# A graph layer on one Trainium2 core: 16 gathers of rows of P replaced by row loads that SyncE issues

## The chip, the cores and the metric

The kernel runs on one core of a Trainium2 chip. The metric is the device time of one execution in microseconds. A core has TensorE (PE), VectorE (DVE), ScalarE (ACT), GpSimd (POOL) and SyncE (SP), each with its own stream of instructions, and 16 DMA engines that they share. Engines wait for one another by semaphores only.

## What is computed

12500 nodes with 64 features, 200000 edges sorted by their target `dst`:

```python
h = jnp.maximum(_layernorm(x, axis=-1), 0.0)
e = jnp.concatenate([h[src], h[dst]], axis=1)            # edge by edge
m = jax.nn.relu(e @ W1 + b1) @ W2 + b2
s = jax.ops.segment_sum(m, dst, num_segments=n_nodes)
cnt = jax.ops.segment_sum(ones, dst, num_segments=n_nodes)
out = x + s / jnp.maximum(cnt, 1.0)[:, None]
```

## The kernel before, in words

A first stage computes for every node P = h @ (upper half of W1) and Q = h @ (lower half) + b1 and writes both as tables of 512-byte rows to HBM (`p_table`, `q_table`). An edge then needs relu(P[src] + Q[dst]).

Edges are cut into chunks of 128, four chunks to a quad, two quads to a couple. The loop over couples m = 0 to 182 is what the text calls rounds. The first 26 quads are treated apart, as a dense product (below). For a couple m:

- POOL gathers its rows of P, `gather` (L632): one indirect DMA for each chunk of 128 edges, with the row numbers in a column of `src_e` (L645). They land in `g`, a ring of 28 quads (14 couples). Before every fourth quad POOL waits on `u_psum` (L643), so that it runs at most so many quads ahead of the sums as `ahead` says (28 at first, 8 in the last third).
- SyncE loads a broadcast row of target numbers for every two couples (`load_rows`, L526, L529) and a window of 128 rows of Q for a group of quads (`load_window`, L520, L524). The window's address comes from a register; `first_nodes` (L431, L433) loads 8 such numbers at once from SBUF for every 4 couples.
- TensorE spreads the window of Q over the edges (`spread_q`), VectorE adds the rows of P (`add_rows`, L1062, L1068), ScalarE takes the relu (`relu`, L783), TensorE sums by target (`sum_edges`, which counts `u_psum`).

Beside this runs the dense product for the first 59 nodes' edges. In rounds 3 to 45 a tally of source numbers is made (5 tallies a round) and stored by SyncE (`store_tallies`). From round 52 (`PRODUCT_ROUND`) to round 176, VectorE makes 5 or 6 products a round (`product_of`, L1123, L1128). For each of them SyncE loads a tally row, broadcast to 128 partitions, into one of 6 buffers (`load_tallies`, L552, L557); load i waits for product i - 6.

The order on SyncE is written out in `fast` (L575) and `dense` (L561): in round m the row load (m even), the windows, then the tally loads for round m - 2. SyncE runs in order; a wait holds everything behind it. `load_rows` waits for a spread of round m - 3, `load_tallies` for a product.

VectorE's `add_rows(m)` waits for a count of the slot's semaphore, which `rows_landed` (L426) works out:

```python
dve.wait_ge(gathered[slot(Q0 + 2 * m) // 2], rows_landed(m))
```

Of the kernel before, what the change touches and what calls it, by code (L numbers as in the profile page):

```python
# [8 lines left out]
I32 = mybir.dt.int32  # L9
# [5 lines left out]
NODES, FEAT, HID, EDGES = 12500, 64, 128, 200000  # L15
# [16 lines left out]
QE = 512  # L32
# [4 lines left out]
QT = -(-QUADS // 128)  # L37
RAW, RAW_A = 10, 6
SLOTS, RING = 36, 28
# [10 lines left out]
COUPLES = -(-(QUADS - Q0) // 2)  # L50
# [16 lines left out]
def couple(m):  # L67
    return range(Q0 + 2 * m, min(Q0 + 2 * m + 2, QUADS))


def couple_of(n):
    return (n - Q0) // 2
# [89 lines left out]
PRODUCT_ROUND = tally_round(len(TALLIES) - 1) + 7  # L162
# [18 lines left out]
    return SPAN if k < SPANS - 1 else TAIL  # L181


MEAN_AT_OF = [BLOCK_END[k] + 2 for k in MEAN_BLOCK]
MEAN_AT_OF[0] = PRODUCT_LAST + 4
while MEAN_AT_OF[0] in MEAN_AT_OF[1:]:
# [9 lines left out]
def gnn_kernel(nc, x, src, dst, W1, b1, W2, b2, out):  # L196
    p_table = nc.dram_tensor("p_table", [NODES, HID], F32).ap()
# [5 lines left out]
    with ctx:  # L203
        def sb(name, shape, dt=F32):
            return ctx.enter_context(nc.sbuf_tensor(name, shape, dt))

        def sem(name):
            return ctx.enter_context(nc.semaphore(name))
# [49 lines left out]
        real = sb("real", [128, QE])  # L258
# [2 lines left out]
        widest = sb("widest", [1, 1], I32)  # L261
        shift = sb("shift", [128, MOST])
        base = sb("base", [128, QT * 128])
        base_i = sb("base_i", [1, QT * 128], I32)
        idx_raw = sb("idx_raw", [128, 4 * RAW], I32)
        src_e = sb("src_e", [128, QT * 512], I32)
        rel_e = sb("rel_e", [128, QT * 512])
# [5 lines left out]
        g = sb("g", [128, SLOTS, 4 * HID])  # L273
# [11 lines left out]
        def above_ring(at, words, dt):  # L285
# [75 lines left out]
                "tally_staged tally_out")  # L361
        p_rows_in, turned_done, product_done, edges_psum, added_done, v_dense_psum, dense_added, dense_range = sems(
            "p_rows_in turned_done product_done edges_psum added_done v_dense_psum dense_added dense_range")
        tally_in = [sem(f"tally_in{k}") for k in range(BUFFERS)]
        o_psum, most_done, inverse_done, mean_done, out_done = sems("o_psum most_done inverse_done mean_done out_done")

# [28 lines left out]
        def chunks_of(n):  # L395
            return CHUNKS - 4 * n if n == QUADS - 1 else 4
# [14 lines left out]
        def slot(n):  # L411
            return (n - Q0) % RING
# [5 lines left out]
        def chunks_in(m):  # L418
            return sum(chunks_of(n) for n in couple(m))

        def rows_of_p(m):

            k = slot(Q0 + 2 * m)
            return g[:, k:k + 2, :].rearrange("p k c -> p (k c)")[:, 0:HID * chunks_in(m)]

        def rows_landed(m):  # L426

            rounds, k = divmod(m, RING // 2)
            return 128 * (rounds - (2 * k < RAW)) + 16 * chunks_in(m)

        def first_nodes(eng, n):  # L431

# [38 lines left out]
        def _(sp):  # L471
# [80 lines left out]
            def load_tallies(i, k, d):  # L552
                if i >= BUFFERS:
# [4 lines left out]
                             tally_table[row:row + digits, :].rearrange("(o a) b -> o (a b)", o=1)  # L558
                             .to_broadcast([128, 512 * digits])).then_inc(tally_in[i % BUFFERS], 16)

            def dense(m):  # L561
                if m == TALLY_ROUND - 3:
                    sp.dma_start(q_dense, q_table[0:DENSE, :]).then_inc(q_dense_in, 16)
                for i in range(DGROUPS):
                    if m == tally_round(TALLY_LAST[i]) + 6:
                        store_tallies(i)
                if m == PRODUCT_ROUND:
                    load_p_rows(0)
                for k, d in products_in(m - 2):
                    load_tallies(DENSE * k + d, k, d)  # L570
                for k in range(1, SPANS):
                    if m == SPAN_FIRST[k - 1] + 4:
                        load_p_rows(k)

            def fast():  # L575
                stores = 0
                sp.wait_ge(rel_out, 16)
                for m in range(COUPLES):
                    if m % 2 == 0:
                        load_rows(m // 2)  # L580
                    for n in couple(m):
                        if (n - Q0) % 8 == 0:
                            firsts = first_nodes(sp, n)
                        if n == GROUPS[GROUP[n]][0]:
                            load_window(GROUP[n], firsts[(n - Q0) % 8])
                    dense(m)
                    if m == MEAN_AT[STORES[stores][0] - 1] + 7:
                        store_means(stores)
                        stores += 1
                while stores < len(STORES):  # L590
                    store_means(stores)
                    stores += 1
# [15 lines left out]
        @block.gpsimd  # L608
        def _(pool):
            nc.gpsimd.memset(ident[:, :], 0.0).then_inc(idents, 1)  # L610
            pool.wait_ge(idents, 1)
            nc.gpsimd.affine_select(out=ident[:, :], in_=ident[:, :], compare_op=ALU.not_equal, fill=1.0,
                                    base=0, pattern=[[-1, 128]], channel_multiplier=1).then_inc(idents, 1)
            nc.gpsimd.iota(columns[:, :], pattern=[[1, WIN]], base=0, channel_multiplier=0,
                           allow_small_or_imprecise_dtypes=True).then_inc(consts, 1)
            nc.gpsimd.iota(rows_f[:, :], pattern=[[0, 1]], base=0, channel_multiplier=1,
                           allow_small_or_imprecise_dtypes=True).then_inc(consts, 1)
            nc.gpsimd.iota(shift[:, :], pattern=[[WIN, MOST]], base=0, channel_multiplier=0,
                           allow_small_or_imprecise_dtypes=True).then_inc(consts, 1)
# [12 lines left out]
            def gather(n):  # L632
                r = n - Q0
                if r == RAW or n % 128 == 0:
                    pool.wait_ge(src_table, n // 128 + 1)
                if r == RAW_SLOT:
                    pool.wait_ge(raw_psum, RAW // 2)
                if r == HT_SLOT:
                    pool.wait_ge(q_psum, UNITS)
                if r >= RING and r % 4 == 0:  # L640

                    ahead = max(AHEAD_LEAST, RING - 4 * ((r - RING) // AHEAD_STEP))
                    pool.wait_ge(u_psum, (r - ahead) // 2 + 2)  # L643
                for j in range(chunks_of(n)):
                    nc.gpsimd.indirect_dma_start(  # L645
                        out=g[:, slot(n), j * HID:(j + 1) * HID], out_offset=None, in_=p_table,
                        in_offset=bass.IndirectOffsetOnAxis(ap=src_e[:, 4 * n + j:4 * n + j + 1], axis=0))\
                        .then_inc(gathered[slot(n) // 2], 16)

            def fast():  # L650
                for n in range(Q0 + RING, QUADS):
                    gather(n)

            def general():
                first_rows_in(pool)
                pool.wait_ge(src_table, QT)

                for n in range(QUADS):
                    pool.wait_ge(rows_used, n + 1)
                    for j in range(4):  # L660
                        nc.gpsimd.indirect_dma_start(
                            out=g[:, 0, j * HID:(j + 1) * HID], out_offset=None, in_=p_table,
                            in_offset=bass.IndirectOffsetOnAxis(ap=src_e[:, 4 * n + j:4 * n + j + 1], axis=0))\
                            .then_inc(rows_in, 16)

            for n in range(Q0 + RAW, Q0 + RING):
                gather(n)
            if_one_window(pool, fast, general)
# [186 lines left out]
        def _(dve):  # L855
# [125 lines left out]
            first = Q0  # L981
            nc.vector.memset(base[:, 0:Q0], 0.0).then_inc(base_done, 1)
            for k, (to, size) in enumerate(GROUP_SIZES):
# [6 lines left out]
                first = to  # L990
# [35 lines left out]
            dve.wait_ge(worst_done_i, 1)  # L1026
            nc.vector.tensor_reduce(widest[:, :], worst_i[:, 0:QUADS], AX.X, ALU.max).then_inc(widest_done, 1)
            nc.vector.tensor_copy(spans_i[:, :], bank[1][0:1, :]).then_inc(span_done_i, 1)
            nc.vector.tensor_copy(base_i[:, :], base[0:1, :]).then_inc(windows, 1)
            for t in range(QT):  # L1030
                dve.wait_ge(dst_psum, t + 1)
                w = base[:, 128 * t:128 * (t + 1)].rearrange("e (o q) -> e o q", o=1)
# [29 lines left out]
            def add_rows(m):  # L1062
                dve.wait_ge(zq_done, m + 1)
                if 2 * m < RAW:
                    dve.wait_ge(raw_p_done, 2 * m + 2)
                else:
                    dve.wait_ge(gathered[slot(Q0 + 2 * m) // 2], rows_landed(m))
                nc.vector.tensor_tensor(rows_of_p(m), z[:, 0:HID * chunks_in(m)], rows_of_p(m), ALU.add)\  # L1068
                    .then_inc(z_done, 1)

# [450 lines left out]
```

## Time and profile before

| | |
|---|---|
| time, median of 3 runs | 1858.81 us (1855.78 to 1859.71) |
| profiled execution | 1856.12 us, span 1854.3 us |
| busy: PE, DVE, ACT, POOL | 67%, 78%, 68%, 74% |
| granted TensorE clock, mean | 0.839 |
| instructions | 25270 |
| HBM read, written | 360.00 MB, 18.13 MB |

The span is the time from the first to the last instruction of the profiled execution; the time of the execution holds 1.8 us more. Busy shares are averages over stages with different limits, and POOL's spans are rough: between two gathers it stands for a short time that the profile calls "issue". SyncE's instructions (register steps, register loads, DMA issues) do not count as busy, so it has no share here; what it does is read from its queue's timeline.

### The profile page before, as it was taken

What the parts mean: (1) busy time and instruction counts of PE and PEld (TensorE: products, weight loads), DVE (VectorE), ACT (ScalarE), POOL (GpSimd) and SP (SyncE); (2) the same over time, 40 slices, a digit from 0 to 9 for tenths busy, and PEclk for the clock granted to TensorE, in tenths of its full rate; (3) what the DMA queues carried; (4) which work ended last, traced back from release to release, by engine and by line L of the source; (5) the groups of instructions that cost most, each with busy time, mean ns of one, the idle gap of its engine ahead of it and who ended that gap; (6) DMA issues with size and microseconds to landing.
All of it is one profiled execution on the core that took longest, in us unless ns stands there. A gap on an engine that the chain in (4) does not pass through costs nothing.

```text
span 1854.3 us, 25270 instructions
## 1 busy us (share of the span) xinstructions
PE 1238.8 (67%) x7515; PEld 1039.3 (56%) x7516; DVE 1451.3 (78%) x2820; ACT 1254.5 (68%) x2500; POOL 1380.9 (74%) x1468
## 2 busy tenths in 40 slices
PE   4868888667566666566576666576576666666776
PEld 3757666556455555455565555465565554555555
DVE  9678777545338888888888888988988888989852
ACT  3239999767346676767666767767767767777665
POOL 7677777777777777777777777777777777777774
PEclk9879999888877788878877878878878888888788
DMA  8743333323348888878888888888888888888872
GB/s 193 217 142 116 95 98 109 83 82 95 102 127 247 236 252 245 252 239 251 248 242 244 246 254 254 248 242 247 249 258 241 256 251 258 257 251 242 241 212 74
DMA packets 242153, 379.97 MB, mean 205 GB/s; under 512 B 43148, under 2 KB 115486, under 8 KB 242010
## 3 DMA queue, kind: packets, MB, share of 16 engines
q1 hardware_dynamic: 194757, 283.66, 50.0%
q0 software_dynamic: 46688, 94.40, 20.7%
q8 instruction: 62, 1.02, 0.2%
q14 instruction: 82, 0.66, 0.1%
q10 hardware_dynamic: 564, 0.23, 0.1%
HBM read 360.00 MB, written 18.13 MB: 204 GB/s over the span
## 4 chain that ended last, share of the span: by engine, by line
POOL 69%; issue 23%; DVE 3%; DMA 2%; PE 2%; ACTq 0%; ACT 0%; DVEq 0%; SPq 0%; POOLq 0%
POOL g L645 69%; DMA g<-tally_table 1%; DVE rows_b L907 1%; DMA g<-p_table,src_e 1%; DVE g L1128 1%; DVE norms L891 1%; PE bank L1363 1%; PE z L1244 0%; PE bank L1392 0%; PE bank L1244 0%; PE bank L1370 0%; DMA p_table<-g 0%; PE bank L1381 0%; DVE g L1068 0%; PE z L1350 0%
## 5 line engine op out<-in xcount | busy, mean ns | idle before, releaser
L645 POOL DMA_INDIRECT g<-p_table,src_e x1419 | 1341.5, 945 | 441.1 <-issue 431.3
L1128 DVE SCALAR_TENSOR_TENSOR g<-z,norms,g 128x1024 bf16<-128x1024 f32 (+1 forms) x767 | 884.6, 1213 | 14.3 <-DMA g<-tally_table 13.3
L1363 PE MATMUL bank<-work,g 128*128 128x128 f32 x2918 | 500.2, 342 | 5.8 <-ACT g L783 5.7
L1363 PEld LDWEIGHTS bank<-work,g 128*128 128x128 f32 x2918 | 462.8, 249 | 61.5 <-issue 50.2
L1068 DVE TENSOR_TENSOR g<-z,g 128x1024 f32<-128x1024 f32 x183 | 223.0, 1218 | 276.2 <-DMA g<-p_table,src_e 270.0
L783 ACT ACTIVATE g<-g 128x1024 f32<-128x1024 f32 x183 | 192.6, 1053 | 349.5 <-DVE g L1068 349.2
L774 ACT ACTIVATE work<-columns,rel_e 128x128 f32<-128x128 f32 x1048 | 320.3, 390 | 0.0
L1370 PE MATMUL bank<-ident,count 128*1 128x128 f32 x436 | 89.5, 318 | 333.8 <-DVE acc L1078 333.6
L1350 PE MATMUL z<-work 128*128 128x128 f32 x1478 | 203.4, 296 | 62.1 <-issue 28.5
L1350 PEld LDWEIGHTS z<-work 128*128 128x128 f32 x1478 | 195.0, 213 | 66.8 <-issue 57.9
L1370 PEld LDWEIGHTS bank<-ident,count 128*1 128x1 f32 x436 | 24.8, 84 | 369.4 <-DVE acc L1078 351.6
L1350 PE MATMUL z<-w,work 128*128 128x128 f32 x1440 | 200.8, 299 | 42.1 <-issue 22.7
L1350 PEld LDWEIGHTS z<-w,work 128*128 128x128 f32 x1440 | 193.1, 215 | 45.0 <-issue 41.4
L796 ACT ACTIVATE g<-g,norms 128x512 bf16<-128x512 f32 x212 | 147.5, 717 | 0.0
L767 ACT ACTIVATE work<-work 128x1024 f32<-128x1024 f32 (+2 forms) x166 | 144.4, 870 | 4.2
L789 ACT COPY sums_u<-bank 128x128 f32<-128x128 f32 (+1 forms) x158 | 44.5, 282 | 149.4 <-PE bank L1363 148.8
L779 ACT ACTIVATE work<-work 128x1024 f32<-128x1024 f32 x131 | 138.4, 1057 | 4.2
L801 ACT ACTIVATE g<-g 128x512 bf16<-128x512 bf16 x212 | 127.7, 623 | 0.0
L1120 DVE TENSOR_SCALAR g<-bank,norms 128x125 bf16<-128x125 f32 x212 | 64.7, 345 | 50.9 <-PE z L1406 49.2
L1381 PE MATMUL bank<-sums_u,w 128*64 128x128 f32 (+1 forms) x316 | 98.6, 404 | 0.9
L1406 PE MATMUL z<-g 128*125 128x512 bf16 x212 | 70.2, 419 | 19.3 <-ACT g L801 13.8
L1392 PE MATMUL bank<-fold,acc 65*125 65x65 f32 x200 | 34.9, 330 | 61.4 <-DVE acc L1078 59.5
(143 smaller groups left out, 949.6 us busy)
## 6 DMA issues: line engine op xcount, KB each, us to landing
g<-tally_table SPq DMA_DIRECT2D x708, 256.0 KB
rel_q<-rel_table SPq DMA_DIRECT2D x46, 512.0 KB
rows_b<-rel_table SPq DMA_DIRECT2D x46, 512.0 KB
g<-p_table,src_e POOLq DMA_INDIRECT x1419
g<-tally_table SPq DMA_DIRECT2D x59, 128.0 KB
work<-q_table SPq DMA_DIRECT2D x97, 64.0 KB
w<-q_table SPq DMA_DIRECT2D x96, 64.0 KB
g<-p_table SPq DMA_DIRECT2D x12, 512.0 KB
```

Source lines behind the costliest of these rows:

```text
L645: nc.gpsimd.indirect_dma_start(out=g[:, slot(n), j * HID:(j + 1) * HID], out_offset=None, in_=p_table, in_offset=bass.IndirectOffsetOnAxis ...
L767: nc.scalar.activation(to, to, ACT.Relu, bias=1.0, scale=-1.0, accum_out=count[:, j:j + 1])\
L774: last = nc.scalar.activation(member[:, m % 2, c, :], columns[:, :], ACT.Abs, bias=rel_e[:, NC + 8 * m + c:NC + 8 * m + c + 1], scale=-1.0)
L779: nc.scalar.activation(to, to, ACT.Relu, bias=1.0, scale=-1.0)
L783: nc.scalar.activation(rows_of_p(m), rows_of_p(m), ACT.Relu).then_inc(r_done, 1)
L796: nc.scalar.activation(low_hot[p % TALLY_PLACES], low_digits, ACT.Abs, bias=low_key[:, j:j + 1], scale=1.0)\
L801: nc.scalar.activation(low_hot[p % TALLY_PLACES], low_hot[p % TALLY_PLACES], ACT.Relu, bias=1.0, scale=-1.0)\
L1068: nc.vector.tensor_tensor(rows_of_p(m), z[:, 0:HID * chunks_in(m)], rows_of_p(m), ALU.add)\
L1128: nc.vector.scalar_tensor_tensor(product[i % BUFFERS][:, 0:w], turned[:, 0:w], minus_q[:, d:d + 1], tally_row[i % BUFFERS][:, 0:w], ALU.ma ...
L1350: last = nc.tensor.matmul(z[:, at:at + HID], spreads[m % 2][:, at:at + 128], qw[i % WINDOWS], start=True, stop=True)
L1363: last = nc.tensor.matmul(u_bank[k % 2][:, at:at + WIN], g[:, slot(n), HID * c:HID * (c + 1)], member[:, m % 2, 4 * (n % 2) + c, :], start ...
L1370: nc.tensor.matmul(v_bank[FEAT:FEAT + 1, at:at + WIN], count[:, j % COUNTS:j % COUNTS + 1], ident[:, :], start=j == parts[0], stop=j == pa ...
```

## The change

For 16 couples (22, 29, 36, 43, 50, 60 and then every eleventh up to 170) the last chunk of the couple is no longer gathered by POOL. SyncE loads its 128 rows of P one by one, each with a DMA of 1 x 128 numbers, into the same place in `g`. The rows of one chunk are spread over rounds: 20 in a round before `PRODUCT_ROUND`, 12 in a round from there on, and what is left in the chunk's last round, which is the couple's own. In each such round SyncE first loads the row numbers from SBUF into registers, then issues a register step and a DMA for each row. The row numbers themselves come into SBUF (`row_src`: three partitions each of `base_i`, which grows from 1 to 128 partitions, and of `real`) by 16 small loads at the start of `fast`. Two semaphores, `row_in`, count the rows of even and odd chunks; `add_rows` waits for them in the 16 couples, and `rows_landed` counts one gather less there. Before a chunk's first rows SyncE waits until the couple that last used the slot has been summed.

```diff
+ROW_FIRST, ROWS_EARLY, ROWS_LATE = 16, 20, 12
+def row_chunks():
+    m, chunks = ROW_FIRST, []
+    while True:
+        rows, rounds = 0, []
+        while rows < 128:
+            more = min(ROWS_EARLY if m < PRODUCT_ROUND else ROWS_LATE, 128 - rows)
+            rounds.append((m, range(rows, rows + more)))
+            rows, m = rows + more, m + 1
+        if m >= COUPLES - 1:
+            return chunks
+        chunks.append((m - 1, rounds))
...
+        def gathers_in(n):
+            return chunks_of(n) - (couple_of(n) in ROW_COUPLES and n == couple(couple_of(n))[-1])
...
+            def load_row_src(i):
+                n = couple(ROW_COUPLES[i])[-1]
+                at, c = n * QE, chunks_of(n) - 1
...
+                sp.dma_start(row_src[i], edges[c:c + 1, :], allow_slow_non_contiguous=n < 128).then_inc(row_src_in, 16)
+            def load_chunk_rows(m):
+                i, rows = ROW_AT[m]
+                n = couple(ROW_COUPLES[i])[-1]
+                if rows[0] == 0:
+                    sp.wait_ge(u_psum, ROW_COUPLES[i] - RING // 2 + 1)
+                _, nodes = nc.values_load_multi_w_load_instructions(
+                    row_src[i][:, rows[0]:rows[-1] + 1], engines=[sp.engine], min_val=0, max_val=NODES - 1,
+                    skip_runtime_bounds_check_because="src holds nodes")
+                for p, node in zip(rows, nodes):
+                    c = chunks_of(n) - 1
+                    sp.dma_start(g[p:p + 1, slot(n), HID * c:HID * (c + 1)], p_table[bass.ds(node, 1), :])\
+                        .then_inc(row_in[i % 2], 16)
...
             def fast():
                 stores = 0
+                for i in range(len(ROW_CHUNKS)):
+                    load_row_src(i)
                 sp.wait_ge(rel_out, 16)
...
                     dense(m)
+                    if m == ROW_FIRST - 1:
+                        sp.wait_ge(row_src_in, 16 * len(ROW_CHUNKS))
+                    if m in ROW_AT:
+                        load_chunk_rows(m)
...
-                for j in range(chunks_of(n)):
+                for j in range(gathers_in(n)):
                     nc.gpsimd.indirect_dma_start(
...
+                if m in ROW_COUPLES:
+                    i = ROW_COUPLES.index(m)
+                    dve.wait_ge(row_in[i % 2], 16 * 128 * (i // 2 + 1))
```

How the instructions stand, at three places. The first is POOL, all gathers of the loop over couples. Before:

```order
L645 DMA g<-p_table,src_e 128x128 x72
L440 TENSOR_LOAD widest
L440 ISA x2
L441 COMPARE_AND_BRANCH
L645 DMA g<-p_table,src_e 128x128 x1347
```

and with the change:

```order
L700 DMA g<-p_table,src_e 128x128 x72
L469 TENSOR_LOAD widest
L469 ISA x2
L470 COMPARE_AND_BRANCH
L700 DMA g<-p_table,src_e 128x128 x1331
```

Sixteen gathers are gone, 1403 are left.

The second is SyncE in rounds 18 to 20, before the products. `rows_b` and `rel_q` hold the rows of target numbers, `work` a window of Q; an ISA row is the register step ahead of a DMA from a register's address. Before:

```order
L529 DMA rows_b<-rel_table 128x2048
L524 ISA
L524 DMA work<-q_table 128x128
L529 DMA rel_q<-rel_table 128x2048
L433 TENSOR_LOAD base_i
```

and with the change, from the same row load on:

```order
L558 DMA rows_b<-rel_table 128x2048
L553 ISA
L553 DMA work<-q_table 128x128
L602 TENSOR_LOAD base_i
L607 ISA
L607 DMA g<-p_table 1x128
```

Behind the window there stands now a register load of 20 numbers, and the last pair shown stands 20 times; then the same again for the next round, before the row load of round 20.

The third is SyncE in round 64, among the products, where the tally loads (`g<-tally_table`) follow the window. Before:

```order
L529 DMA rel_q<-rel_table 128x2048
L433 TENSOR_LOAD base_i
L524 ISA
L524 DMA w<-q_table 128x128
L557 DMA g<-tally_table 128x1024 x5
L524 ISA
L524 DMA work<-q_table 128x128
L557 DMA g<-tally_table 128x1024 x6
```

and with the change:

```order
L558 DMA rel_q<-rel_table 128x2048
L462 TENSOR_LOAD base_i
L553 ISA
L553 DMA w<-q_table 128x128
L586 DMA g<-tally_table 128x1024 x5
L602 TENSOR_LOAD base_i
L607 ISA
L607 DMA g<-p_table 1x128
```

The pair at the end stands 12 times, and only then come the next round's window and its six tally loads.

## Rows read from the trace of the kernel before

**Rows 1.** The chain that ended last, by engine, from the page.

```profile
POOL 69%; issue 23%; DVE 3%; DMA 2%; PE 2%; ACTq 0%; ACT 0%; DVEq 0%; SPq 0%; POOLq 0%
```

**Rows 2.** The page's groups: busy us, mean ns of one, idle before, releaser.

```profile
L645 POOL DMA_INDIRECT g<-p_table,src_e x1419 | 1341.5, 945 | 441.1 <-issue 431.3
L1128 DVE SCALAR_TENSOR_TENSOR g<-z,norms,g 128x1024 bf16<-128x1024 f32 (+1 forms) x767 | 884.6, 1213 | 14.3 <-DMA g<-tally_table 13.3
```

**Rows 3.** The waits: us in total, times, longest us; SPq is SyncE's queue.

```profile
POOL g L645 <- issue: 431.3, 1415, 0.3
DVE g L1068 <- DMA g<-p_table,src_e: 270.0, 134, 8.9
...
DVE g L1128 <- DMA g<-tally_table: 13.3, 16, 2.0
...
POOL g L645 <- PE bank L1363: 1.0, 3, 0.4
...
SPq L557 <- DVE g L1128: 808.0, 719, 23.6
```

**Rows 4.** Timeline of SyncE, rounds 101 and 102: start us, us, what.

```profile
1006.03 0.34 SPq L524 DMA_DIRECT2D w<-q_table  x1
1009.66 6.34 SPq L557 DMA_DIRECT2D g<-tally_table  x6
1016.05 0.43 SPq L529 DMA_DIRECT2D rows_b<-rel_table  x1
1016.66 0.34 SPq L524 DMA_DIRECT2D w<-q_table  x1
1019.35 6.34 SPq L557 DMA_DIRECT2D g<-tally_table  x6
```

**Rows 5.** SyncE's instructions by line: duration ns min/median/max, first and last start.

```profile
L524 SPq FUSED_REGOPS  x193: 37/37/48, 122.1 to 1810.3; - x193
L524 SPq MOVE work<-q_table x97: 29/29/38, 122.2 to 1810.4; - x97
L524 SPq DMA_DIRECT2D work<-q_table x97: 333/343/1272, 122.3 to 1810.5; - x97
L557 SPq DMA_DIRECT2D g<-tally_table x767: 319/320/1187, 519.1 to 1791.6; - x192
L479 SPq DMA_DIRECT2D acc<-in_src_dram x1: 249/249/249, 21.2 to 21.2; - x1
L433 SPq TENSOR_LOAD <-base_i x46: 1069/1676/2832, 120.4 to 1793.6; - x46
L440 SPq TENSOR_LOAD <-widest x1: 470/470/470, 119.1 to 119.1; - x1
```

**Rows 6.** Timeline of SyncE at the start and at rounds 1, 16, 52, 171.

```profile
0.73 0.46 SPq L482 DMA_DIRECT2D idx_raw<-in_src_dram  x1
...
122.70 0.32 SPq L563 DMA_DIRECT2D g<-q_table  x1
123.08 0.34 SPq L529 DMA_DIRECT2D rows_b<-rel_table  x1
123.60 0.34 SPq L524 DMA_DIRECT2D work<-q_table  x1
...
195.08 0.33 SPq L529 DMA_DIRECT2D rel_q<-rel_table  x1
...
498.85 0.33 SPq L529 DMA_DIRECT2D rel_q<-rel_table  x1
...
1704.69 0.87 SPq L524 DMA_DIRECT2D work<-q_table  x2
```

**Rows 7.** Timelines of VectorE (the add of round 169) and POOL (last gather).

```profile
1716.11 1.22 DVE L1068 TENSOR_TENSOR g<-z,g 128x1024 f32<-128x1024 f32 x1 [0.94 <-DMA g<-p_table,src_e]
...
1835.26 0.94 POOL L645 DMA_INDIRECT g<-p_table,src_e  x1 [0.30 <-issue]
```

**Rows 8.** DMA share from 1000 us; packets of 600 to 1600 us; ScalarE's queue, first 20 us.

```profile
1000.00:1100.00 100.00, 61.55 (x363) 52.61 (x362) 86.62 (x145) 68.05 (x139) 75.62 (x81) 0.79 0.85 244
...
q1 hardware_dynamic: 121978, 195.34, 63.3%
...
q10 hardware_dynamic: 564, 0.23, 6.1%
```

**Rows 9.** The chain in order of time, its longest pieces from 1740 us on.

```profile
1749.81 3.65 DMA g<-tally_table
1759.86 5.23 DMA g<-tally_table
```

More of the change, by code:

```diff
@@ L181, in span_of @@
     return SPAN if k < SPANS - 1 else TAIL
+ROW_FIRST, ROWS_EARLY, ROWS_LATE = 16, 20, 12
[10 more added lines that the diff above has]
+        chunks.append((m - 1, rounds))
+ROW_CHUNKS = row_chunks()
+ROW_COUPLES = [m for m, _ in ROW_CHUNKS]
+ROW_AT = {m: (i, rows) for i, (_, rounds) in enumerate(ROW_CHUNKS) for m, rows in rounds}
+assert len(ROW_CHUNKS) <= 24 and ROW_COUPLES[0] >= RING // 2
 MEAN_AT_OF = [BLOCK_END[k] + 2 for k in MEAN_BLOCK]
@@ L263, in gnn_kernel @@
         base = sb("base", [128, QT * 128])
-        base_i = sb("base_i", [1, QT * 128], I32)
+        base_i = sb("base_i", [128, QT * 128], I32)
+        places = [(k, q) for k in (base_i, real[:, :].bitcast(I32)) for q in (32, 64, 96)]
+        row_src = [k[q:q + 1, 128 * i:128 * (i + 1)] for k, q in places for i in range(4)]
         idx_raw = sb("idx_raw", [128, 4 * RAW], I32)
@@ L363, in gnn_kernel @@
             "p_rows_in turned_done product_done edges_psum added_done v_dense_psum dense_added dense_range")
+        row_src_in = sem("row_src_in")
+        row_in = [sem(f"row_in{k}") for k in range(2)]
         tally_in = [sem(f"tally_in{k}") for k in range(BUFFERS)]
@@ L424, in rows_of_p @@
             return g[:, k:k + 2, :].rearrange("p k c -> p (k c)")[:, 0:HID * chunks_in(m)]
+        def gathers_in(n):
+            return chunks_of(n) - (couple_of(n) in ROW_COUPLES and n == couple(couple_of(n))[-1])
         def rows_landed(m):
-            rounds, k = divmod(m, RING // 2)
-            return 128 * (rounds - (2 * k < RAW)) + 16 * chunks_in(m)
+            first = m % (RING // 2) + (RING // 2 if 2 * (m % (RING // 2)) < RAW else 0)
+            return 16 * sum(gathers_in(n) for c in range(first, m + 1, RING // 2) for n in couple(c))
         def first_nodes(eng, n):
@@ L559, in load_tallies @@
                              .to_broadcast([128, 512 * digits])).then_inc(tally_in[i % BUFFERS], 16)
+            def load_row_src(i):
+                n = couple(ROW_COUPLES[i])[-1]
+                at, c = n * QE, chunks_of(n) - 1
+                edges = src[at:at + QE].rearrange("(e c) -> c e", c=4) if n < 128 else \
+                    src[at:at + QE].rearrange("(c e) -> c e", c=4)
+                sp.dma_start(row_src[i], edges[c:c + 1, :], allow_slow_non_contiguous=n < 128).then_inc(row_src_in, 16)
[11 more added lines that the diff above has]
+                        .then_inc(row_in[i % 2], 16)
             def dense(m):
@@ L1028, in _ @@
             nc.vector.tensor_copy(spans_i[:, :], bank[1][0:1, :]).then_inc(span_done_i, 1)
-            nc.vector.tensor_copy(base_i[:, :], base[0:1, :]).then_inc(windows, 1)
+            nc.vector.tensor_copy(base_i[0:1, :], base[0:1, :]).then_inc(windows, 1)
             for t in range(QT):
```

## The prediction

> **What bounds the kernel now.** I read the chain of waits first: 69% of it is POOL and 23% "issue" [rows 1], so the reader sees one engine that strings gather behind gather. The groups of the page give the gathers' size: 1419 of 945 ns, and the idle time ahead of them is nearly all "issue" [rows 2]. The waits say the same from both ends [rows 3]: POOL lost 431.3 us to issue in 1415 steps (0.305 us each) and 1.0 us to TensorE, while VectorE waited 270.0 us for gathered rows and 13.3 us for tally rows. A gather therefore costs 0.945 + 0.305 = 1.25 us, a round (one couple, 8 gathers) 10.0 us, and sixteen gathers 20.0 us.
>
> Then SyncE, because the change puts its work there. Its queue's waits show 808.0 us behind VectorE's products [rows 3], which looks like plenty of room. The timeline shows how that room lies [rows 4]: six tally loads start 1.2 us apart, each released by the product six places ahead; then come the row load and the window; then SyncE stands for about 2.3 us (1017.0 to 1019.35) or 3.3 us (1006.4 to 1009.66) until the next round's first product is done. The rows have to be issued between one round's tally loads and the next round's.
>
> **What SyncE pays for one row.** SyncE runs in order, so I price by durations and by the gaps in its timeline. A window load from an address in a register takes FUSED_REGOPS, MOVE and a DMA of 343 ns; a tally load from a fixed address 320 ns [rows 5]. From the end of one DMA to the start of the next lie about 0.05 us (122.70 + 0.32 to 123.08), and 0.18 us where the two register steps stand between (123.08 + 0.34 to 123.60) [rows 6]. No DMA of one 512-byte row from a register address is in this trace. The nearest is the 1x320 tail of the edge list, 0.249 us from a fixed address [rows 5]; adding 0.02 for the register address (343 against 320) gives 0.27, and with 0.18 ahead of it **0.45 us per row**. The ends: 0.43 without that 0.02, and 0.52 if the row costs as much as the window (0.34 + 0.18). I take 0.45, since the single-row shape is the nearer one.
>
> The register load: 8 values take 1.68 us at the median, the last one (5 values) 1.07, one value 0.47 [rows 5]. That is 0.17 us per value: **1.7 us for 8, 2.4 for 12, 3.75 for 20**. The ends are 1.68 whatever the number, and in proportion (2.5 and 4.2); I take the line, as the three measured sizes lie on it.
>
> So a 20-row round adds 3.75 + 20 x 0.45 = 12.75 us to SyncE, a 12-row round 2.4 + 5.4 = 7.8, an 8-row round 1.7 + 3.6 = 5.3. The table of chunks gives 155 rounds, 16 to 170: 31 of 20 rows, 109 of 12, 15 of 8, together 2048 rows.
>
> **The sum.** What SyncE issues in those rounds anyway: in rounds 16 to 51 some 36 us (18 row loads at 0.37, 9 register loads at 1.7, 18 windows at 0.53, 12 tally stores at 0.37); in rounds 54 to 146 per round 5.9 tally loads at 0.37, a window at 0.53, half a row load (0.24) and a quarter of a register load (0.43), 3.4 us; from 147 on a second window, 3.9 us. With 93 and 24 such rounds and 2.4 us for rounds 52 and 53 that is 410 us.
>
> - Rounds 16 to 51: 31 x 12.75 + 5 x 5.3 + 36 = 458 us. They took 303.8 us (195.08 to 498.85) [rows 6].
> - Rounds 52 to 170: 109 x 7.8 + 10 x 5.3 + 410 = 1313 us, or 11.0 to 11.5 us per round. They took 1205.8 us (498.85 to 1704.69) [rows 6].
>
> SyncE needs 1771 us where the kernel gave it 1509.6. It becomes **the engine that sets the pace**, in both stretches: +262 us. Late next are the tally loads queued behind the rows; VectorE's products wait for them, ScalarE and TensorE for VectorE, and then POOL, whose gathers may run only so far ahead of u_psum. So the 16 gathers saved lie on an engine that now waits, and I cost their removal at nothing. If that cover is gone, they are worth 20 us.
>
> The 16 loads of row numbers stand ahead of round 0's row load, which VectorE's first spread needs: at 0.25 to 0.46 us each (the 1x320 load, and the first load of indices) [rows 5, 6] plus the gap, 5 to 8 us; I take 6. The new waits cost nothing more: the rows' slot was freed some three rounds before SyncE gets there, and VectorE's wait for the rows of couple c falls after the loads of round c, which it needs anyhow.
>
> At the end SyncE comes out of round 170 with VectorE near the end of round 168, not at its start as now, so some 8 us of the lateness is already used; and POOL stands about 2 couples ahead, but its next group waits for couple 169. From there 83 gathers remain, 104 us, and about 18 us after the last (1835.26 to 1854.3) [rows 7]: 134 us from VectorE's round 169, now 138 (1716.11 to 1854.3) [rows 7]. Together -12.
>
> 1854.3 + 262 + 6 - 12 = 2110 us of span, and with the 1.8 us around it (1856.12 against 1854.3) 2112 us. The profiled execution is 2.7 us under the median of the three runs, which is nothing here. A measurement of this kernel tells some 0.2% (4 us) from no change.
>
> **Rivals.**
>
> *Faster: SyncE keeps up.* If a row's issue hides in the waits of SyncE, POOL stays the bound and the 16 gathers are the gain: 1854.3 - 20.0 + 1.8 = 1836 us. It decides where SyncE's 1325 us for rows fall to about 1065, a fifth less, or per stretch at some 0.36 us per row late and 0.2 early. For it: 808 us of waiting [rows 3]. Against it: the free time per round is 2.3 to 3.3 us in one piece [rows 4], and the instructions of a row have their durations in the trace [rows 5]. The Trainium skill, DMA: Bandwidth & Descriptors, section "Issuing engines are not separate DMA queues", says that the time a sequencer takes to start a DMA is usually small relative to the DMA itself. By that rule the rows would hide and the result be this rival's. For a tally load the trace agrees (0.32 us of issue; in the chain 3.65 to 5.23 us of transfer [rows 9]); for single rows it counts 2048 issues against few bytes. Chance 0.07.
>
> *Slower still: the loop through the six tally buffers.* With the rows between them the six tally loads go out in a burst, and the last must wait until the product before has freed its buffer. With a landing of 5.2 us [rows 9], six products at 1.2 [rows 2] or the transfers' own pace, and an add of rows with its sums between (1.9 us), that loop closes about 2 us later than SyncE's 12.8; shared over two rounds this is +1.0 us for 117 rounds: 2112 + 117 = 2229 us. Against it: with a quiet queue at the start of each burst the landing should be nearer 3.7. Chance 0.10.
>
> *A single DMA ring.* The 16 DMA engines are 0.85 busy now [rows 8]. If all rows went through one of them, 12 rows with two packets each (data and semaphore), at 35 ns (the 564 packets of ScalarE's queue, 6.1% of 16 x 20 us) to 83 ns (121978 packets in 63.3% of 16 x 1000 us) [rows 8], add 0.8 to 2.0 us per 10 us round to that engine: 0.94 to 1.05 busy. At the upper end a round takes 10.5 us and the kernel about 1856 + 117 x 0.5 = 1915 us, were SyncE cheap; under SyncE's 11.0 it hides. The Trainium skill, same page, section "Why a DMA increments its semaphore by 16 and not by 1", says that a DMA from SyncE uses as many engines as divide its slowest dimension, the lowest-numbered ones; a single descriptor then means the first engine each time. No run here shows which engine a packet took. Chance 0.04.
>
> *A smaller bill.* Register loads flat at 1.7 us and 0.40 per row: 361 us early, 9.8 us per round late, which is under POOL's 10.0, so part of the early lag is recovered: about 1868 us. Chance 0.06.
>
> **How the numbers follow.** The forecast itself has 0.71, and 0.02 is for no change, where the fifth comes out nearly exact. Slower: 0.71 + 0.10 + 0.04 + 0.06 = 0.91; faster 0.07; same 0.02. The forecast's own ends: register loads flat, -140 us (109 x 0.7 + 31 x 2.05), to 1970; rows at 0.43, -41; rows at 0.52, +143; register loads in proportion, +25. The range takes the lowest likely sum, 1965, and reaches up to the loop's 2229: 1965 to 2230.
>
> **What would show it.** Right: SyncE's row DMAs near 0.27 us and 0.45 us apart, register loads near 2.4 and 3.75 us; row loads of rounds 16 and 52 some 460 us apart and product rounds of 11 us; VectorE waiting for tally rows instead of gathers, POOL waiting for u_psum; the chain on SyncE. Wrong: rows under 0.36 us apart, rounds still at 10 us with POOL's gaps at 0.3 us, or a DMA share near 1.

## The result, and the profile after

The changed kernel takes 2031.2 us (median of 8 runs, 2030.1 to 2037.23) beside 1855.62 us for the kernel before in the same comparison: a ratio of 1.0948, interval 1.0934 to 1.0963. It is slower, as forecast, by 176 us where the forecast had 253. The profiled execution took 2036.51 us with a span of 2034.7.

The chain that ended last, of the changed kernel's page, by engine and by line:

```profile
SPq 33%; DMA 23%; issue 20%; DVE 14%; PE 4%; ACT 3%; POOL 3%; DVEq 1%; POOLq 0%; ACTq 0%
DMA g<-tally_table 21%; SPq L607 17%; DVE g L1186 10%; SPq L586 5%; SPq L602 5%; SPq L462 3%; POOL g L700 3%; SPq L553 1%; ACT g L851 1%; ACT g L856 1%; PE bank L1302 1%; SPq L558 1%; DMA g<-p_table,src_e 1%; PE bank L1421 1%; PE z L1302 1%
```

POOL held 69% of it before [rows 1] and holds 3% now. In its place stand SyncE's queue (L607 the rows, L602 their register loads, L586 the tally loads) and the landing of tally rows.

The waits of the changed kernel, and those of SyncE's queue: us in total, times, longest us.

```profile
POOL g L700 <- issue: 411.1, 1348, 0.3
...
DVE g L1186 <- DMA g<-tally_table: 279.1, 199, 10.8
POOL g L700 <- PE bank L1421: 219.3, 54, 26.7
...
SPq L586 <- DVE g L1186: 74.8, 150, 4.5
```

Against [rows 3]: SyncE's 808.0 us behind VectorE's products have shrunk to 74.8. VectorE waits 279.1 us for tally rows (13.3 before). POOL, which lost 1.0 us to TensorE, now loses 219.3 us in 54 stops; that is the u_psum wait ahead of every fourth quad's gathers. Its issue steps are still 0.3 us each and a gather takes 946 ns on the page (945 before), so the gathers themselves are as before; there are 16 fewer, and POOL stands still instead.

Half of SyncE's 74.8 us of waits for products lie outside the rounds with rows. In rounds 52 to 170 alone (584 to 1892 us) they come to 38.1 us, where the kernel before waited 762.4 us in the same rounds (499 to 1704 us). The change, then before:

```profile
SPq L586 <- DVE g L1186: 38.1, 104, 1.3
```

```profile
SPq L557 <- DVE g L1128: 762.4, 667, 23.6
```

So SyncE is now the engine with hardly any room left. A slower TensorE is no rival for that: its granted clock over the whole span is 0.804 in the mean, between its two levels (0.839 before), but it holds 4% of the chain, and SyncE's own work fills these 1308.7 us but for some 40.

SyncE's instructions by line: duration ns min/median/max, first and last start. The second row of L602 is that line in the stretch of 20-row rounds alone.

```profile
L607 SPq FUSED_REGOPS  x2048: 37/37/42, 213.2 to 1891.6; - x187
L607 SPq MOVE g<-p_table x2048: 29/29/37, 213.3 to 1892.0; - x187
L607 SPq DMA_DIRECT2D g<-p_table x2048: 224/228/795, 213.4 to 1892.1; - x187
L602 SPq TENSOR_LOAD <-base_i x111: 526/942/2798, 211.1 to 1393.8; - x111
L586 SPq DMA_DIRECT2D g<-tally_table x767: 319/430/2391, 600.9 to 1972.9; - x192
L462 SPq TENSOR_LOAD <-base_i x46: 1070/1868/2187, 125.6 to 1974.9; - x46
...
L602 SPq TENSOR_LOAD <-base_i x36: 526/1452/2798, 211.1 to 573.5; - x36
```

A row's DMA takes 0.228 us. A register load takes 0.94 us at the median of the 111 from `base_i` (mostly 12 numbers), 1.45 us where most have 20: less than the 8-number load of L462, 1.87. A tally load, 0.32 us before [rows 5], is at 0.43 at the median now. Added up over the trace, the 767 tally loads hold SyncE for 413 us, where they held it for 259 before.

SyncE's timeline, marks and two late rounds of it: start us, us, what.

```profile
199.20 0.33 SPq L558 DMA_DIRECT2D rel_q<-rel_table  x1
...
575.67 8.09 SPq L607 DMA_DIRECT2D g<-p_table  x20
583.81 0.35 SPq L558 DMA_DIRECT2D rel_q<-rel_table  x1
...
1083.67 4.08 SPq L586 DMA_DIRECT2D g<-tally_table  x6
1088.92 4.85 SPq L607 DMA_DIRECT2D g<-p_table  x12
1093.95 0.36 SPq L553 DMA_DIRECT2D work<-q_table  x1
1094.36 3.41 SPq L586 DMA_DIRECT2D g<-tally_table  x6
1098.93 5.20 SPq L607 DMA_DIRECT2D g<-p_table  x12
1104.18 0.36 SPq L558 DMA_DIRECT2D rel_q<-rel_table  x1
...
1892.50 0.91 SPq L553 DMA_DIRECT2D work<-q_table  x2
```

The three marks are rounds 16, 52 and 171, as in [rows 6]. Rounds 16 to 51 take 583.81 - 199.20 = 384.6 us (303.8 before), rounds 52 to 170 take 1308.7 us (1205.8 before). The round from 1083.67 to 1094.36 is 10.69 us without a hole on SyncE: six tally loads in one bunch (4.08 us, where six at the old duration and gap would be 2.2), a register load, twelve rows (0.42 us apart), a window. Before, the tally loads stood 1.2 us apart, each at its product's pace [rows 4]; now they leave together, and then no tally load leaves for 6.6 us. Read singly from the trace, the first four loads of a bunch take 0.42 to 0.43 us at the median, the fifth 0.86 and the sixth 0.72.

### The profile page after: what moved, and what is told of

The parts are those of the page before. It is cut to its first block, busy times and chain, and to the rows that moved or that the text cites. A ratio compares the mean times of both kernels' runs of the same rounds, so it can differ in the third digit from the quotient of the medians.

```text
span 2034.7 us, 31570 instructions
## 1 busy us (share of the span) xinstructions
PE 1264.4 (62%) x7515; PEld 1068.4 (53%) x7516; DVE 1455.7 (72%) x2820; ACT 1256.8 (62%) x2500; POOL 1365.7 (67%) x1452
## 4 chain that ended last, share of the span: by engine, by line
SPq 33%; DMA 23%; issue 20%; DVE 14%; PE 4%; ACT 3%; POOL 3%; DVEq 1%; POOLq 0%; ACTq 0%
DMA g<-tally_table 21%; SPq L607 17%; DVE g L1186 10%; SPq L586 5%; SPq L602 5%; SPq L462 3%; POOL g L700 3%; SPq L553 1%; ACT g L851 1%; ACT g L856 1%; PE bank L1302 1%; SPq L558 1%; DMA g<-p_table,src_e 1%; PE bank L1421 1%; PE z L1302 1%
## 5 line engine op out<-in xcount | busy, mean ns | idle before, releaser
L700 POOL DMA_INDIRECT g<-p_table,src_e x1403 | 1326.6, 946 | 638.1 <-issue 411.1
L1186 DVE SCALAR_TENSOR_TENSOR g<-z,norms,g 128x1024 bf16<-128x1024 f32 (+1 forms) x767 | 894.8, 1215 | 281.1 <-DMA g<-tally_table 279.1
L1421 PE MATMUL bank<-work,g 128*128 128x128 f32 x2918 | 527.1, 354 | 3.1 <-ACT g L838 3.0
L1421 PEld LDWEIGHTS bank<-work,g 128*128 128x128 f32 x2918 | 491.1, 262 | 60.6 <-issue 52.1
L1126 DVE TENSOR_TENSOR g<-z,g 128x1024 f32<-128x1024 f32 x183 | 221.5, 1210 | 38.1 <-DMA g<-p_table,src_e 24.2
L1408 PE MATMUL z<-w,work 128*128 128x128 f32 x1440 | 196.4, 295 | 68.4 <-DVE g L1126 58.7
L1439 PE MATMUL bank<-sums_u,w 128*64 128x128 f32 (+1 forms) x316 | 103.5, 422 | 16.6 <-ACT sums_u L844 16.1
L1105 DVE TENSOR_SCALAR_CACHE_REDUCE work<-rows_b,rows_f 128x1024 f32<-128x1024 bf16 x26 | 33.1, 1272 | 93.6 <-DMA rows_b<-rel_table 93.6
L1105 DVE TENSOR_SCALAR_CACHE_REDUCE work<-rel_q,rows_f 128x1024 f32<-128x1024 bf16 x26 | 33.0, 1274 | 79.4 <-DMA rel_q<-rel_table 77.9
```

The costliest lines, as they stand in the source:

```text
L700: nc.gpsimd.indirect_dma_start(out=g[:, slot(n), j * HID:(j + 1) * HID], out_offset=None, in_=p_table, in_offset=bass.IndirectOffsetOnAxis ...
L1186: nc.vector.scalar_tensor_tensor(product[i % BUFFERS][:, 0:w], turned[:, 0:w], minus_q[:, d:d + 1], tally_row[i % BUFFERS][:, 0:w], ALU.ma ...
L1408: last = nc.tensor.matmul(z[:, at:at + HID], spreads[m % 2][:, at:at + 128], qw[i % WINDOWS], start=True, stop=True)
L1421: last = nc.tensor.matmul(u_bank[k % 2][:, at:at + WIN], g[:, slot(n), HID * c:HID * (c + 1)], member[:, m % 2, 4 * (n % 2) + c, :], start ...
```

## The experiments

Two theories stood after the result. **A**, the prediction's sum read strictly: each instruction has its price on SyncE, and the bill adds up to the end. **B**: early lateness is made good when later rounds have room, and among the products it matters where the block of rows lies, since the tally loads behind it start late and all at once. Times of before are those of the same comparison.

**e1: the early half alone** (five chunks, rounds 16 to 51).

```diff
-ROW_CHUNKS = row_chunks()
+ROW_CHUNKS = [c for c in row_chunks() if c[0] < PRODUCT_ROUND]
```

> Only the five chunks of rounds 16 to 50 are loaded by rows (20 a round); the other eleven are gathered again. Theory A (SyncE's work adds up to the end, as predicted): the 82 us that SyncE is late at round 52 stay, less the 27 us that it led VectorE there: about 1900 to 1935 us. Theory B (lateness only lasts where the rounds behind it have no room, and among the products it is the place of the rows between the tally loads that takes the room): the rounds from 52 on have their 1.3 us of room back and make the lateness good, POOL never stops, and five gathers less show: 1848 to 1860 us, with SyncE's round 52 still near 584 us.

Measured: 1849.58 us, before 1857.14, ratio 0.9954 (0.9936 to 0.9971). VectorE's adds of rounds 52 and 80 in e1's timeline, and POOL's stops on TensorE:

```profile
588.24 1.23 DVE L1126 TENSOR_TENSOR g<-z,g 128x1024 f32<-128x1024 f32 x1 [3.19 <-PE z L1408]
...
827.52 1.23 DVE L1126 TENSOR_TENSOR g<-z,g 128x1024 f32<-128x1024 f32 x1
```

```profile
POOL g L700 <- PE bank L1421: 1.3, 2, 0.9
```

The same adds in the kernel before:

```profile
545.56 1.22 DVE L1068 TENSOR_TENSOR g<-z,g 128x1024 f32<-128x1024 f32 x1 [8.67 <-DMA g<-p_table,src_e]
...
827.31 1.22 DVE L1068 TENSOR_TENSOR g<-z,g 128x1024 f32<-128x1024 f32 x1 [1.89 <-DMA g<-p_table,src_e]
```

So VectorE is 43 us late at round 52 and level again at round 80: 28 rounds at 8.55 us each. The lateness costs nothing in the end, because POOL was never stopped and its gathers lay ready. Taken alone, the half whose rounds hold the most rows makes the kernel 7.6 us faster. That is B.

**e2: the late half alone** (eleven chunks, from round 52 on).

```diff
-ROW_FIRST, ROWS_EARLY, ROWS_LATE = 16, 20, 12
+ROW_FIRST, ROWS_EARLY, ROWS_LATE = 52, 20, 12
```

> Only rounds from 52 on load rows (12 a round, eleven chunks); nothing is loaded by rows before. Both theories: rounds of 11.0 us instead of 10.0 for some 120 rounds, 1955 to 1980 us. If instead the early rounds carried most of the loss (a theory C), under 1900 us. The sum of the two halves' losses tells whether they add: with B the early half alone costs nothing and still the whole change cost 176 us against some 110 here.

Measured: 1972.47 us, ratio 1.0622 (1.0603 to 1.0641). Taken alone, the halves are worth -8 and +115 us, the whole +176: the two runs do not add up to the change. What the early rows cost shows only where the late rows leave no room to catch up. Tally loads are bunched here as well:

```profile
L586 SPq DMA_DIRECT2D g<-tally_table x767: 319/430/2341, 528.9 to 1910.0; - x192
```

**e3: the same rows, spread between the tally loads.** Same chunks, same rows per round; the register load goes ahead of a round's tally loads and two rows behind each of them.

```diff
+                between = chunk_rows(m) if m in ROW_AT and products_in(m - 2) else iter(())
+                next(between, None)
                 for k, d in products_in(m - 2):
                     load_tallies(DENSE * k + d, k, d)
+                    next(between, None)
+                    next(between, None)
+                for _ in between:
+                    pass
...
-                    if m in ROW_AT:
+                    if m in ROW_AT and not products_in(m - 2):
```

> All sixteen chunks and the same numbers of rows per round as in the change; among the products the register load stands ahead of the round's tally loads and two rows behind each of them, instead of all rows behind the sixth. Theory A (SyncE's total of work sets the pace): the same instructions, so the same time, 2015 to 2035 us. Theory B (the place does it: tally loads bunched behind a block of rows take 0.55 us each in place of 0.32 and the loop through six buffers runs dry): rounds of 9.6 to 10.0 us among the products, the early lateness only partly made good, 1860 to 1905 us.

Measured: 1893.66 us, ratio 1.019 (1.0169 to 1.0212). SyncE's instructions by line, a piece of its timeline, and the waits of e3:

```profile
L586 SPq DMA_DIRECT2D g<-tally_table x767: 319/355/1431, 604.6 to 1836.4; - x192
L612 SPq DMA_DIRECT2D g<-p_table x2048: 224/228/304, 216.5 to 1752.5; - x187
```

```profile
602.68 0.35 SPq L558 DMA_DIRECT2D rows_b<-rel_table  x1
...
1100.87 0.33 SPq L586 DMA_DIRECT2D g<-tally_table  x1
1101.38 0.72 SPq L612 DMA_DIRECT2D g<-p_table  x2
1102.15 0.35 SPq L586 DMA_DIRECT2D g<-tally_table  x1
1102.70 0.68 SPq L612 DMA_DIRECT2D g<-p_table  x2
...
1761.17 0.43 SPq L558 DMA_DIRECT2D rel_q<-rel_table  x1
```

```profile
DVE g L1198 <- DMA g<-tally_table: 117.6, 165, 11.4
...
POOL g L712 <- PE bank L1433: 71.0, 16, 15.4
```

SyncE's waits of e3 in the rounds between the first and the last mark (603 to 1761 us):

```profile
SPq L586 <- DVE g L1198: 36.1, 116, 0.9
```

The work is the same to the instruction, and 138 us are gone. Rows cost what they cost in the change (0.228 us); tally loads are back at 0.36 us at the median, and all 767 together hold SyncE for 277 us where the change has 413. Those 136 us are nearly the whole difference. The first and last marks are rounds 54 and 172: 9.82 us per round, under POOL's 10.0. SyncE has no more room here than in the change (36.1 us of waits for products, 38.1 there), so its work sets the pace in both. What the order changes is the price of the tally loads: the same instructions fit into a 10-us round when the tally loads do not leave in a bunch. What is left of the loss is the early lateness, which at 9.82 us per round is hardly made good.

**e4: no rows at all.** The 16 gathers are dropped and nothing replaces them: those chunks' edges take what their slot held.

```diff
-                    if m in ROW_AT:
-                        load_chunk_rows(m)
...
-                if m in ROW_COUPLES:
-                    i = ROW_COUPLES.index(m)
-                    dve.wait_ge(row_in[i % 2], 16 * 128 * (i // 2 + 1))
```

> The sixteen gathers are dropped and no row is loaded in their place (the edges of these chunks take what the slot held before): what the change could gain at most. If POOL alone is the bound: sixteen gathers at 1.25 us less, 1834 to 1838 us. If another engine stands close behind, as VectorE at 8.7 us of a 10 us round might: less gain, 1840 to 1852 us.

Measured: 1836.73 us, ratio 0.9894 (0.9877 to 0.991): 20.4 us, the sixteen gathers at 1.25 us each. This is the most that the change could give.

**e5: rows and gathers both.** Every gather stays; the rows go into a tile that nothing reads.

```diff
-            return chunks_of(n) - (couple_of(n) in ROW_COUPLES and n == couple(couple_of(n))[-1])
+            return chunks_of(n)
...
-                    sp.dma_start(g[p:p + 1, slot(n), HID * c:HID * (c + 1)], p_table[bass.ds(node, 1), :])\
+                    sp.dma_start(base[p:p + 1, HID * (i % 2):HID * (i % 2 + 1)], p_table[bass.ds(node, 1), :])\
```

> All row loads as in the change, but into a tile that nothing reads any more, and POOL gathers all sixteen chunks as before: what the saved gathers are worth while SyncE's queue sets the pace. If they lie on an engine that waits (the prediction, and theory B): within 4 us of the change, 2028 to 2040 us. If they count in full or in part: up to 20 us more, 2040 to 2051 us.

Measured: 2036.73 us, ratio 1.0978 (1.0961 to 1.0995), against the change's 1.0948 (1.0934 to 1.0963). The intervals just touch: the gathers saved are worth some 5 us in the change, if anything, and not 20; in e5 POOL has 192.0 us of stops to hide them in.

**e6: the same row DMAs from fixed addresses.** Row 97 p for row p, so the data are wrong rows of P; no register load and no register steps.

```diff
-                _, nodes = nc.values_load_multi_w_load_instructions(
...
-                for p, node in zip(rows, nodes):
-                    c = chunks_of(n) - 1
-                    sp.dma_start(g[p:p + 1, slot(n), HID * c:HID * (c + 1)], p_table[bass.ds(node, 1), :])\
+                for p in rows:
+                    c, node = chunks_of(n) - 1, 97 * p
+                    sp.dma_start(g[p:p + 1, slot(n), HID * c:HID * (c + 1)], p_table[node:node + 1, :])\
```

> The same 2048 row loads at the same places, but from row numbers written into the program (row 97 p for partition p, not the edge's): no register loads, no register steps, so about 0.27 us a row in place of 0.41 and 0.94 or 1.45 us a round less. The DMA engines get the same work. SyncE's block of rows among the products shrinks from 5.9 to 3.3 us, about the room of 2.3 to 3.3 us that it had, and an early round from 10.7 to 6.5 us. Theory B: 1836 to 1860 us. A rival by which the rows' DMAs themselves (the ring of one DMA engine, or the queue that takes them) hold the rest up: 1950 us or more.

Measured: 1838.85 us, ratio 0.9909 (0.9895 to 0.9924). SyncE's row loads in one round of its timeline, and waits of e6:

```profile
1103.40 3.52 SPq L604 DMA_DIRECT2D g<-p_table  x12
```

```profile
SPq L586 <- DVE g L1183: 356.3, 475, 19.0
...
POOL g L697 <- PE bank L1418: 5.9, 5, 2.3
```

2048 DMAs of 512 bytes, as many as in the change and in the same block, cost nothing: the time is within 2 us of e4's. Only SyncE's hold differs, 3.5 us per round (0.29 per row) instead of 5.9 with the register load. That is little over the 2.3 to 3.3 us that SyncE stood per round [rows 4], and SyncE still waits 356.3 us for products. So it is SyncE's time per row that counts, not the transfers.

**e7: spread, with fewer rows.** e3's code, 16 rows per early round, and no chunk from couple 147 on (13 chunks).

```diff
+ROW_FIRST, ROWS_EARLY, ROWS_LATE = 16, 16, 12
+ROW_CHUNKS = [c for c in row_chunks() if c[0] < 147]
```

> A version for use, if theory B holds: thirteen chunks, 16 rows a round before the products (four chunks and a part, about SyncE's free time there), 12 rows a round among the products behind the tally loads, two behind each, and no rows after couple 145, where a round has a second window load. Thirteen gathers less at 1.25 us: 1838 to 1848 us, below the early half alone (1849.6). Theory A: as much SyncE work as nine late chunks ask, over 1930 us.

Measured: 1848.0 us (8 runs, 1843.55 to 1854.52), ratio 0.9954 (0.994 to 0.9969). That beats the kernel before, though no better than e1: POOL was still stopped for 19.3 us, seven times.

**e8: register loads without DMAs, late half.** Six register loads per round in place of the rows, all gathers kept; meant to hold SyncE with no DMA.

```diff
+                for _ in range(6):
+                    nc.values_load_multi_w_load_instructions(
+                        row_src[i][:, rows[0]:rows[-1] + 1], engines=[sp.engine], min_val=0, max_val=NODES - 1,
+                        skip_runtime_bounds_check_because="src holds nodes")
```

> As the late half alone, but in place of the rows SyncE only loads the round's row numbers into registers six times over (6 x 0.97 = 5.8 us for 12 numbers, about what 12 rows and one load took); no row DMA goes out, and POOL gathers everything. If SyncE's time between the tally loads is what costs: as the late half, 1960 to 1985 us, with rounds of 11 us and the fifth and sixth tally load over 0.5 us. If the row DMAs themselves do it: 1855 to 1870 us.

Measured: 1856.37 us, ratio 0.9999 (0.999 to 1.0008). The trace has no register load of that line: nothing used the values, and the instructions are not in the program that ran. So this is the kernel before with eleven loads of row numbers, and it tells only that those cost nothing. It is no test of the hold; e11 is.

**e9: spread, and started once the lateness is made good.** e3's code, no rows in rounds 51 to 79, no chunk from couple 147 on (11 chunks).

```diff
+ROW_FIRST, ROWS_EARLY, ROWS_LATE, CATCH_UP = 16, 20, 12, 80
...
+        if PRODUCT_ROUND - 1 <= m < CATCH_UP:
+            m = CATCH_UP
...
+ROW_CHUNKS = [c for c in row_chunks() if c[0] < 147]
```

> A version for use: the five early chunks at 20 rows a round, then no rows until round 80, where the early half alone had its lateness made good, then six chunks to couple 145 with two rows behind each tally load. Eleven gathers less, and POOL should not have to stop: 1840 to 1845 us. If the rounds with rows between the tally loads are still slower than POOL's 10.0 us, or stall it: 1846 to 1856 us.

Measured: 1842.38 us (6 runs, 1840.32 to 1848.62), before 1854.53, ratio 0.9934 (0.9916 to 0.9952). This version is 12 us faster than the kernel before, with eleven gathers saved (13.8 us of POOL), and so the fastest here that computes the layer. VectorE's add of round 80 and POOL's stops in e9:

```profile
828.13 1.21 DVE L1140 TENSOR_TENSOR g<-z,g 128x1024 f32<-128x1024 f32 x1
```

```profile
POOL g L714 <- PE bank L1435: 4.2, 3, 1.9
```

Round 80 is level with the kernel before (827.3), and POOL is hardly stopped at all.

**e10: the register load by itself.** The kernel before, its base_i shifted by six places, so that each group of eight numbers begins at a multiple of 32 bytes in the tile (before, 8 bytes past one).

```diff
-        base_i = sb("base_i", [1, QT * 128], I32)
+        base_i = sb("base_i", [1, QT * 128 + 8], I32)
...
-                base_i[0:1, n:min(n + 8, QUADS)], engines=[eng.engine], min_val=0, max_val=NODES - 1,
+                base_i[0:1, n + 6:min(n + 8, QUADS) + 6], engines=[eng.engine], min_val=0, max_val=NODES - 1,
```

> The kernel before, with the eight window starts that SyncE and VectorE load into registers every four rounds moved by six places, so that each group of eight starts at a multiple of 32 bytes. It asks why 12 row numbers took 0.94 us where 8 window starts take 1.68. If the start's place in memory sets it: 0.6 to 0.8 us on SyncE. If something else of this load does (the partition, what was issued ahead of it): still 1.68. The time as before within 0.2% in both cases, since SyncE and VectorE both wait there.

Measured: 1854.99 us, ratio 1.0002 (0.9992 to 1.0011). The register loads of e10 by line and engine:

```profile
L433 SPq TENSOR_LOAD <-base_i x46: 520/532/1801, 116.7 to 1793.2; - x46
L433 DVEq TENSOR_LOAD <-base_i x46: 593/596/1602, 132.2 to 1838.1; - x46
```

Eight numbers take 0.53 us on SyncE instead of 1.68 [rows 5], a little less than the 0.6 expected at least. Where the group begins sets the price at least as much as how many numbers it has. The kernel's time does not move, as SyncE waits there anyway.

**e11: the hold, with a third of the DMAs.** Late half, all gathers kept; per round four times a register load of the round's numbers and one row, into a tile that nothing reads (four rows a round instead of twelve).

```diff
-                _, nodes = nc.values_load_multi_w_load_instructions(
...
+                for p in rows[0:4]:
+                    _, nodes = nc.values_load_multi_w_load_instructions(
...
+                    sp.dma_start(base[p:p + 1, HID * (i % 2):HID * (i % 2 + 1)], p_table[bass.ds(nodes[p - rows[0]], 1), :])\
```

> As the late half alone, but a round's block on SyncE's queue is four times a register load of 12 numbers and one row (4 x (0.95 + 0.41) = 5.5 us in place of 5.9), the rows go to a tile that nothing reads, and POOL gathers everything: a third of the row DMAs in about the same time of SyncE. If the time between the tally loads costs: 1945 to 1975 us, and the tally loads over 0.5 us each. If the row DMAs themselves do: a third of the late half's loss, about 1895 us.

Measured: 1953.26 us, ratio 1.0518 (1.0495 to 1.054), nearly e2's 1.0622. SyncE's instructions by line:

```profile
L586 SPq DMA_DIRECT2D g<-tally_table x767: 319/430/2179, 530.1 to 1892.1; - x192
L603 SPq TENSOR_LOAD <-base_i x484: 527/974/1136, 517.2 to 1831.3; - x162
```

A hold of about 4 x (0.97 + 0.43) = 5.6 us with a third of the rows costs most of what twelve rows cost, and bunches the tally loads to the same 0.43 us (410 us of SyncE in all, e2 408). With e6 (all the DMAs, a hold of 3.5 us, no loss): SyncE's time between the tally loads costs, not the DMAs.

## Why the prediction was right, and where it failed

*Right: which engine, and who waits.* SyncE takes POOL's place in the chain and its work fills both stretches; VectorE waits for tally rows, POOL for u_psum; the saved gathers lie under POOL's stops. The profile shows each, and e5 the last (some 5 us of 20, if anything). Round 16 starts at 199.20 us, 4.1 us later (6 assumed), though that start is loose: runs with the same 16 loads have it between 197.7 and 202.5. From round 171 on the change is 7.4 us quicker than the kernel before (12 assumed).

*Mis-sized: the register load, and by it the early stretch.* The forecast had 2.4 us for 12 numbers and 3.75 for 20, from a line through three loads; they took 0.94 and 1.45. Two of the three loads under that line, those of 5 and 8 numbers, began off a multiple of 32 bytes, and e10 shows what that adds to eight: the line took the price of the place for a price of the number. Over rounds 16 to 51 the register loads of row numbers took 56.6 us where 124.8 were forecast (31 x 3.75 + 5 x 1.7). These 68 us are most of what the stretch took less, 384.6 us and not 458, and that difference, 73 us, is close to the miss in the span (2110 against 2034.7). The row's own price, 0.45 us, was nearly met: 0.41 at the median, 0.42 to 0.43 in the mean.

*Failed: that a tally load costs SyncE the same wherever it stands.* SyncE does set the late pace, as forecast, and 1313 us were forecast for rounds 52 to 170 and 1308.7 measured. But that agreement is luck, by errors that cancel. The register loads took 108 us where 279 were forecast (109 x 2.4 + 10 x 1.7), and the rows some 30 us less; the tally loads hold SyncE for 381 us in these rounds, where they held it for 229 before and the forecast kept them at 0.37 us each with their gap; and 38 us of waits are left. With the tally loads at their old price the mean round, 1308.7 / 119 = 11.0 us, would be about 9.7 (an estimate: 152 us less over 119 rounds), and POOL's 10.0 would set the pace. e3 comes near that case: the same work in another order runs at 9.82 us.

The rival of the loop through the six tally buffers saw the burst, but not what it costs. By that rival SyncE waits for a product to free a buffer; in these rounds it waits for products for 38.1 us in all, and a round takes the 11.0 us of the forecast, without the 1.0 us that the rival adds to it. The time lies in the tally loads themselves, above all the fifth and sixth of a bunch. What holds them stays open.

*Right here, but not in general: that early and late costs add.* The two stretches took 80.8 and 102.9 us more than before; with 4.1 at the start and -7.4 at the end that is the 180.4 us between the spans. They add only because the late rounds have no room. Where nothing follows, the early excess vanishes in 28 rounds (e1), and the late half alone costs 115 us (e2), so some 60 us of the change's loss are early lateness that could not be made good.

*The rivals.* "SyncE keeps up" is refuted for the change, but its point of decision was close: e6, at 0.29 us per row without register loads, gets its result (1838.85 against 1836). It asked 0.36 late and 0.2 early; the early condition was too strict, since e1 makes the lateness good. The Trainium skill, DMA: Bandwidth & Descriptors, section "Issuing engines are not separate DMA queues", calls the time to start a DMA usually small beside the DMA itself. The trace differs for single rows: 0.41 us of SyncE per 512 bytes is what fills its queue, while as many transfers cost nothing when their issue is shorter (e6). The single ring is refuted by e6, which sends as many rows of the same shape without a loss; in the change the DMA share is 0.75 from 600 to 1890 us (0.85 before, from 600 to 1700). The smaller bill was nearest on the early stretch (361 us against 384.6) and had late rounds under 10 us, but like the forecast it missed the dearer tally loads.

## What to carry to other kernels

An idle share of a queue's engine is room only in the pieces in which it lies: a block that is longer than one piece delays what stands behind it, and what then leaves in a bunch can cost more than it did one by one. So spread many small issues between the loads that others wait for, and do so where the engine downstream can still catch up (e9: 12 us gained with eleven chunks, where sixteen chunks in blocks lost 176). Before pricing a register load by its number of values, look at where it begins in its tile. When a forecast comes out, add up the measured terms before trusting its working. Before adding up the excess of two stretches, ask of each whether the next one has room to make it good.

## What the runs showed of the hardware

- A register load of eight 4-byte numbers took 0.53 us on SyncE and 0.60 on VectorE's queue when it began at a multiple of 32 bytes in the tile, 1.68 and 1.85 when it began 8 bytes past one. Among the loads of the change, 0.53 to 2.80 us occur for one line of code.
- A tally load of 256 KB holds SyncE for 0.32 us when they leave 1.2 us apart. In the change's bunches the first four take 0.42 to 0.43 us at the median, the fifth 0.86 and the sixth 0.72, with single ones up to 2.39 us. When a fifth load begins, 0.9 to 1.2 MB that SyncE has issued is still under way (an estimate: bytes of its issues less those of the packets ended by then); whether that amount is what holds it is not shown. SyncE's queue shows no wait on a product for most of it.
- A one-row DMA of 512 bytes cost 0.29 us of SyncE from a fixed address (e6) and 0.41 at the median from a register (the change), of which the DMA itself is 0.228.
